# Attention stage of a three-stage kernel: the product with values turned over, its banks and the order of the work rearranged

## What was changed

The product with values has the exponentials as weights and the values as the moving operand, so that queries stand on partitions. Each block of `vb` gets four more columns, a copy of `vmask` written once, whose products are the four denominators; `osum` and its products are gone. The reciprocal is taken of 128x32 elements, the multiplication takes it broadcast over the 8 features of a head, and a transpose in 32x32 squares brings the result into the layout of `ctxT`. The queries' and keys' products go to the banks of the first half's scores. TensorE multiplies the values of the next block's first half before `contexts(k, 1)`, and both halves' scores of the next block at the end of the body; the values of the second half come behind the transposes. VectorE takes the moments between the two halves and the norm of block k + 2 behind the second `normalise`, ahead of the next softmax.

```diff
+    CW = CH + 4
...
-        vb = sb("vb", [P, 2, HC * G, CH])
+        vb = sb("vb", [P, 2, HC * G, CW])
...
-        rden = sb("rden", [P, HT])
+        rden = sb("rden", [P, HC, 4])
+        ctx_q = sb("ctx_q", [P, HT])
...
-        Vq, Vk = (V[:, 4 * i:4 * i + 4].rearrange("p c d -> p (c d)") for i in range(2))
+        Sq, Sk = (S[:, 0, 4 * i:4 * i + 4].rearrange("p c d -> p (c d)") for i in range(2))
...
-        C = ps("C", [P, 2, HT])
+        C = ps("C", [P, HC, CW])
...
@@ -1418,16 +1420,24 @@
             f_tp.give(pe)
             pe.wait_ge(w_load, 16 * NW)
 
-            def values_scores(k, hf, wv):
-                if hf:
-                    pe.wait_ge(vb_ok.sem, vb_ok.at(k, 1))
-                pe.wait_ge(qm_ok.sem, qm_ok.at(k))
-                pe.wait_ge(km_ok.sem, km_ok.at(k))
+            def values(k, hf, wv):
+                pe.wait_ge(vb_ok.sem, vb_ok.at(k, hf))
                 pe.wait_ge(x4_ok.sem, x4_ok.at(k))
                 for c in range(HC):
                     mm = pe.matmul(V[:, c], x4[:, hf * HC + c].rearrange("p j q -> p (j q)"), wv,
                                    start=True, stop=True)
                 mm.then_inc(v_ps.sem, 1)
+
+            def queries_keys(k, rows, wq, wk):
+                pe.wait_ge(sub_ok.sem, sub_ok.at(k - 1, 1))
+                n = rows.shape[1]
+                pe.matmul(Sq[:, 0:n], wq, rows, start=True, stop=True).then_inc(q_ps.sem, 1)
+                pe.matmul(Sk[:, 0:n], wk, rows, start=True, stop=True).then_inc(k_ps.sem, 1)
+
+            def scores(k, hf):
+                if hf == 0:
+                    pe.wait_ge(qm_ok.sem, qm_ok.at(k))
+                    pe.wait_ge(km_ok.sem, km_ok.at(k))
                 pe.wait_ge(sub_ok.sem, sub_ok.at(k - 1, hf + 1))
                 for c in range(HC):
                     mm = pe.matmul(S[:, hf, c], qm[:, hf * HC + c].rearrange("p j q -> p (j q)"),
@@ -1438,15 +1448,10 @@
                 pe.wait_ge(eT_ok.sem, eT_ok.at(k, hf + 1))
                 pe.wait_ge(vb_ok.sem, vb_ok.at(k, hf + 1))
                 pe.wait_ge(ctx_ok.sem, ctx_ok.at(k, hf))
-                for g in range(G):
-                    a = slice(32 * g, 32 * g + 32)
-                    pe.matmul(C[a, 1].rearrange("p (c q) -> p c q", q=CH), osum[:], eT[:, hf, :, g], start=True,
-                              stop=True)
                 for c in range(HC):
                     for g in range(G):
                         a = slice(32 * g, 32 * g + 32)
-                        mm = pe.matmul(C[a, 0, c * CH:(c + 1) * CH], vb[:, hf, c * G + g], eT[:, hf, c, g],
-                                       start=True, stop=True)
+                        mm = pe.matmul(C[a, c], eT[:, hf, c, g], vb[:, hf, c * G + g], start=True, stop=True)
                 mm.then_inc(av_ps.sem, 1)
 
             def project(k, hf, wo):
@@ -1454,9 +1459,7 @@
                 pe.matmul(TB[:, 0:HT], wo, ctxT[:, hf], start=True, stop=True).then_inc(o_ps.sem, 1)
 
             def body(k, p, kk):
-                k1, n = k + 1, 1 - p
-                if has_main(kk):
-                    values_scores(k, 1, w[:, 2])
+                k1 = k + 1
                 if has_front(kk):
                     pe.wait_ge(xn_ok.sem, xn_ok.at(k1))
                     if has_main(kk):
@@ -1465,36 +1468,39 @@
                         mm = pe.transpose(TB[:, q * P:(q + 1) * P], xn[:, q], ident[:])
                     mm.then_inc(tp.sem, 1)
                 if has_main(kk):
+                    values(k, 1, w[:, 2])
                     contexts(k, 0)
                 if has_front(kk):
                     pe.wait_ge(xnT_ok.sem, xnT_ok.at(k1))
-                    if has_main(kk):
-                        pe.wait_ge(vb_ok.sem, vb_ok.at(k, 2))
-                    pe.matmul(Vq, w[:, 0], chunk_of(xnT, k1), start=True, stop=True).then_inc(q_ps.sem, 1)
-                    pe.matmul(Vk, w[:, 1], chunk_of(xnT, k1), start=True, stop=True).then_inc(k_ps.sem, 1)
+                    queries_keys(k1, chunk_of(xnT, k1), w[:, 0], w[:, 1])
                 if has_main(kk):
                     if not has_front(kk):
                         pe.wait_ge(ch_ok.sem, ch_ok.at(k, 0))
                     project(k, 0, w[:, 3])
+                if has_front(kk):
+                    values(k1, 0, w[:, 2])
+                if has_main(kk):
                     contexts(k, 1)
                 if has_front(kk):
-                    values_scores(k1, 0, w[:, 2])
+                    scores(k1, 0)
                 if has_main(kk):
                     pe.wait_ge(ch_ok.sem, ch_ok.at(k, 1))
                     project(k, 1, w[:, 3])
+                if has_front(kk):
+                    scores(k1, 1)
 
...
             act.wait_ge(power_ok, 2)
+            act.activation(vb[:, :, :, CH:].rearrange("p h c j -> p (h c) j"),
+                           vmask[:].unsqueeze(1).broadcast_to([P, 2 * HC * G, 4]), ACT.Copy)
...
                 for j in range(4):
-                    ins = act.activation(qm[:, 0:nc_, j], Vq[:, 0:nc_ * CH].rearrange("p (c q) -> p c q", q=CH),
+                    ins = act.activation(qm[:, 0:nc_, j], Sq[:, 0:nc_ * CH].rearrange("p (c q) -> p c q", q=CH),
                                          ACT.Copy, scale=jmask[:, j:j + 1])
...
             def body(k, p, kk):
                 if has_main(kk):
                     exponentials(k, 0)
-                    values(k, 1)
                 if has_front(kk):
                     k1 = k + 1
                     act.wait_ge(tp.sem, tp.at(k1))
                     act.activation(chunk_of(xnT, k1), TB[:], ACT.Copy).then_inc(xnT_ok.sem, 1)
                 if has_main(kk):
+                    values(k, 1)
                     exponentials(k, 1)
                 if has_front(kk):
                     queries_keys(k1, 2 * HC)
@@ -1600,9 +1608,13 @@
...
             def normalise(k, hf):
                 v.wait_ge(av_ps.sem, av_ps.at(k, hf + 1))
-                v.reciprocal(rden[:], C[:, 1]).then_inc(rd_ok.sem, 1)
+                v.reciprocal(rden[:], C[:, :, CH:]).then_inc(rd_ok.sem, 1)
                 v.wait_ge(rd_ok.sem, rd_ok.at(k, hf + 1))
-                v.tensor_tensor(ctxT[:, hf], C[:, 0], rden[:], ALU.mult).then_inc(ctx_ok.sem, 1)
+                v.tensor_tensor(ctx_q[:].rearrange("p (c j e) -> p c j e", j=4, e=8),
+                                C[:, :, 0:CH].rearrange("p c (j e) -> p c j e", e=8),
+                                rden[:].unsqueeze(3).broadcast_to([P, HC, 4, 8]), ALU.mult).then_inc(nm_ok.sem, 1)
+                v.wait_ge(nm_ok.sem, nm_ok.at(k, hf + 1))
+                v.transpose(ctxT[:, hf], ctx_q[:]).then_inc(ctx_ok.sem, 1)
 
...
             def body(k, p, kk):
-                k1, n = k + 1, 1 - p
-                if has_front(kk):
-                    front_norm(k1, n)
+                k1, k2 = k + 1, k + 2
                 if has_main(kk):
                     turn(k, 0)
                     softmax_in(k, 1)
                     normalise(k, 0)
+                if has_sum(kk):
+                    front_moments(k2)
+                if has_main(kk):
                     turn(k, 1)
                     residual(k, p, 0)
                     normalise(k, 1)
                 if has_sum(kk):
-                    front_moments(k + 2)
+                    front_norm(k2)
                 if has_front(kk):
                     softmax_in(k1, 0)
                 if has_main(kk):
```

More of the change, by code:

```diff
@@ L1232, in attention_phase @@
         vmask = sb("vmask", [P, 4])
-        osum = sb("osum", [P, CH])
         bmask = sb("bmask", [P, CH])
@@ L1294, in attention_phase @@
         rd_ok = cnt("rd_ok", 2)
+        nm_ok = cnt("nm_ok", 2)
         ctx_ok = cnt("ctx_ok", 2, 1)
@@ L1310, in attention_phase @@
         loads = [(w[:], "attn_w"), (wt[:], "tern_w"), (ident[:], "ident"), (ones[:], "ones"), (jmask[:], "jmask"),
-                 (vmask[:], "vmask"), (osum[:], "osum"), (bmask[:], "bmask")]
+                 (vmask[:], "vmask"), (bmask[:], "bmask")]
         NW = len(loads)
@@ L1490, in _ @@
             pe.wait_ge(means_ok, 1)
-            pe.matmul(Vq[:, 0:HT], w[:, 4], means[:], start=True, stop=True).then_inc(q_ps.sem, 1)
-            pe.matmul(Vk[:, 0:HT], w[:, 5], means[:], start=True, stop=True).then_inc(k_ps.sem, 1)
+            queries_keys(K, means[:], w[:, 4], w[:, 5])
             pe.wait_ge(consts, 1)
@@ L1496, in _ @@
             pe.matmul(C[:, 0, 0:1], ones[:], tern[:, 0:1], start=True, stop=True).then_inc(wsum, 1)
-            values_scores(K, 0, w[:, 6])
+            values(K, 0, w[:, 6])
+            scores(K, 0)
             pe.wait_ge(consts, 2)
@@ L1546, in queries_keys @@
                     a = slice(32 * g, 32 * g + 32)
-                    ins = act.activation(km[a, 0:nc_, g], Vk[a, 0:nc_ * CH].rearrange("p (c q) -> p c q", q=CH),
+                    ins = act.activation(km[a, 0:nc_, g], Sk[a, 0:nc_ * CH].rearrange("p (c q) -> p c q", q=CH),
                                          ACT.Copy)
```

(3 more changed lines are left out.)

## What the kernel has to compute

```python
def _mha_residual(x, Wq, Wk, Wv, Wo, num_heads):      # x: [..., 32, 128], hd = 8
    q = (x @ Wq).reshape(*lead, S, num_heads, hd)
    k = (x @ Wk).reshape(*lead, S, num_heads, hd)
    v = (x @ Wv).reshape(*lead, S, num_heads, hd)
    scores = jnp.einsum('...qhe,...khe->...hqk', q, k) * scale
    attn = jax.nn.softmax(scores, axis=-1)
    ctx = jnp.einsum('...hqk,...khe->...qhe', attn, v)
    return x + ctx.reshape(*lead, S, D) @ Wo
...
x = x + s * g                     # first layer: scan and experts
xn = _layernorm(x, axis=-1)
chunks = xn.reshape(B, nC, 32, D)
chunks = _mha_residual(chunks, Wq_l, Wk_l, Wv_l, Wo_l, 16)
summaries = chunks.mean(axis=2)
global_ctx = _mha_residual(summaries, Wq_g, Wk_g, Wv_g, Wo_g, 16)
s = (chunks + global_ctx[:, :, None, :]).reshape(B, S, D)
g = silu(xn @ (w_ternary * scale).T)
x = x + s * g
```

## Baseline

| what | value |
|---|---|
| profiled execution's own time | 1846.92 us |
| its span | 1845.1 us |
| busy share of the span | PE 83%, DVE 79%, ACT 64%, POOL 59% |
| 1600 to 1640 us, in the attention loop: busy of 40 us | PE 30.05, DVE 34.10, ACT 23.05, POOL 15.11; granted clock 0.96 |
| 1680 to 1720 us, in the attention loop: busy of 40 us | PE 30.95, DVE 33.77, ACT 22.79, POOL 14.70; granted clock 0.91 |
| 1760 to 1800 us, end of the loop and start of the global attention | PE 23.41, DVE 21.80, ACT 11.82, POOL 1.04; granted clock 0.71 |
| DVE waits of 1600 to 1700 us, all for scores (L1590 for L1433) | 9.6 us in 5 waits, the longest 3.8 |

### One profiled run, no edit

How to read it: one execution, slowest core, us unless ns; L and a number is a source line. 1 busy time by engine, 2 the same in 40 slices (tenths; PEclk the granted TensorE clock), 3 DMA queues, 4 the chain that set the end, 5 groups by cost and what they waited for, 6 DMA issues and landing times. The chain is left out here.

```text
span 1845.1 us, 33311 instructions
## 1 busy us (share of the span) xinstructions
PE 1522.8 (83%) x10392; PEld 916.8 (50%) x10392; DVE 1463.3 (79%) x2711; ACT 1173.9 (64%) x1916; POOL 1093.5 (59%) x724
## 2 busy tenths in 40 slices
PE   4998899998888877888888888888888477787866
PEld 2444444444444434555555555555555266665652
DVE  4788888787888756888889888888889378788757
ACT  3556555555556537888788887888888355555534
POOL 3555555555555537878878787787878433333300
PEclk8999989999999996888788887888878698989978
DMA  4555555666555578555565555555555312121002
GB/s 133 158 172 155 171 155 169 177 186 194 181 154 164 153 227 170 137 138 145 139 152 137 136 146 141 149 137 143 144 143 132 111 50 68 45 60 54 2 1 91
DMA packets 275110, 245.50 MB, mean 133 GB/s; under 512 B 22832, under 2 KB 245040, under 8 KB 274992
## 3 DMA queue, kind: packets, MB, share of 16 engines
q1 hardware_dynamic: 274992, 244.05, 48.3%
HBM read 159.56 MB, written 84.41 MB: 132 GB/s over the span
## 5 line engine op out<-in xcount | busy, mean ns | idle before, releaser
L991 POOL TENSOR_TENSOR s_z<-s_a,s_dtb 128x1024 f32<-128x1024 f32 x256 | 596.3, 2364 | 8.4 <-DMA s_dtb<-dt 8.4
L1016 PE MATMUL s_U<-s_dtx,s_bd 32*128 32x256 f32 x2048 | 334.1, 449 | 103.5 <-DVE s_h L1182 71.4
L328 POOL TENSOR_TENSOR m_hid<-m_hb,m_cb 128x512 f32<-128x512 f32 x128 | 201.6, 1575 | 277.9 <-DVE m_hb L681 277.9
L1167 DVE TENSOR_TENSOR s_a<-s_h,s_dA 128x512 f32<-128x512 f32 x512 | 326.8, 679 | 34.0 <-ACT s_dA L1106 33.2
L1016 PEld LDWEIGHTS s_U<-s_dtx,s_bd 32*128 32x128 f32 x2048 | 198.9, 207 | 209.9 <-DVE s_h L1182 121.3
L1106 ACT ACTIVATE s_dA<-s_z 128x512 f32<-128x512 f32 x512 | 286.3, 592 | 11.9 <-DVE s_a L1167 6.1
L1182 DVE TENSOR_TENSOR s_h<-s_a,s_U 128x512 f32<-128x512 f32 x460 | 293.3, 677 | 0.0
L1098 ACT ACTIVATE s_z<-s_z 128x1024 f32<-128x1024 f32 x256 | 267.0, 1043 | 5.2 <-POOL s_z L991 5.2
L550 ACT ACTIVATE m_sl<-m_gu 128x512 f32<-128x512 f32 x144 | 85.7, 595 | 226.0 <-PE m_gu L386 225.7
L1060 PE MATMUL s_Y<-s_h,s_cd 128*32 128x256 f32 x2048 | 187.0, 529 | 0.2 <-DVE s_h L1182 0.2
L385 PE MATMUL m_gu<-m_xnT,m_gate_w 128*128 128x512 f32 x288 | 160.2, 640 | 0.0
(11 more groups left out here) (180 smaller groups left out, 2728.5 us busy)
## 6 DMA issues: line engine op xcount, KB each, us to landing
m_cb<-cs SPq DMA_DIRECT2D x64, 512.0 KB, 8.4
bcd<-m_bcd SPq DMA_DIRECT2D x32, 1024.0 KB, 12.0
s_dtb<-dt SPq DMA_DIRECT2D x256, 128.0 KB, 2.9
s_dtx<-dtx SPq DMA_DIRECT2D x128, 128.0 KB, 3.0
s_bd<-bcd SPq DMA_DIRECT2D x128, 128.0 KB, 3.1
s_cd<-bcd SPq DMA_DIRECT2D x256, 64.0 KB, 2.9
G<-m_G SPq DMA_DIRECT2D x16, 512.0 KB, 3.0
xc<-m_xc SPq DMA_DIRECT2D x16, 512.0 KB, 11.7
```

What stands on the lines that cost most here:

```text
L328: pool.tensor_tensor(hid[:, s], hb[:, s], cb[:, p, j], ALU.mult).then_inc(hid_ok.sem, 1)
L991: pool.tensor_tensor(z[:, t % ZR].rearrange("p (n d) -> p n d", n=4), a16[:], dtb[:, j % RING, t % 4].unsqueeze(1).broadcast_to([P, 4, DI] ...
L1016: mm = pe.matmul(U[:, t % 2, n // 2, n % 2 * DI:(n % 2 + 1) * DI], bd[r, s, q, n % 2 * P:(n % 2 + 1) * P], dtx[r, s, q], start=True, stop= ...
L1167: v.tensor_tensor(a[:, at], h[:, (t - 1) % HR, at], dA[:, at], ALU.mult).then_inc(v_ok.sem, 1)
```

## Measured

The edit saved 3.2% of the run time.

The changed kernel takes 1788.1 us (median of 4 runs, 1787.34 to 1788.69) against 1846.93 us before (4 runs, 1845.08 to 1847.97): ratio 0.9678, 95% interval 0.9666 to 0.969, so 58.8 us less. The forecast was 1807, range 1793 to 1824; the kernel is faster than the range allows.

The account below looks back on a forecast made before the run. A chain through three engines, none full, was taken to bound the attention block. Saving 2.2 to 2.4 us a block, 37 us in all, plus about 3 us in the global pass: 1846.9 - 40 = 1807 us, range 1793 to 1824.

Parts of the forecast that it names:

- What bounds the loop before: Attention loop, 16 blocks of 18.9 us: no engine is full, a chain through three of them closes each round.
- Values and norm leave the chain: Attention block: values (1.9 us) and norm (1.3) leave the chain, which falls about 3.0 us to 15.3 at full clock.
- VectorE has to fit in: Attention block: VectorE loses 2.2 of 15.5 us; reciprocal from 1.75 to about 0.3, new transpose costs about 0.35.
- Where the clock falls TensorE binds: Attention block: TensorE, then 85% busy, binds at once where the clock falls; 0.8 us a block given back.
- The strongest way to the other side: Denser TensorE work draws the clock to 0.71: block 19 us, kernel about 1852; slower by over 0.2%, chance 0.03.
- The global pass gains 3 us: Global attention's single pass: about 3 us gained by its reciprocal, its products with ones and its values moved ahead.

## Afterwards

### Why the change brought more than was predicted

The change took 58.8 us off the kernel, and 40 were forecast. The main cause of the gain is that the new order of the work, together with the small reciprocals, shortens the block of the attention loop: 18.3 us at full clock before, 15.8 after, over 16 blocks about 40 of the 58.8 us. About 10 more in the loop are TensorE's clock, which fell in ten of the 16 blocks before and in none of the loop's blocks up to 1720 us after. The lead-in to the first softmax gave 4.4 us and the global pass 4.6. The new order with the old product took 1815.7 us (31.6 less than before, a block of 17.3 us), the new product in the old order 1865.9 (18.6 more, as the clock fell in each block), both together 1788.1: the small reciprocals are worth 27.6 us behind the new order. The main cause of the miss is the clock, for which the forecast had set time aside. By stretches the 19 us of the miss are 12.8 in the loop (49.8 against 37), 4.4 in the lead-in (against nothing) and 1.6 in the global pass (4.6 against 3).

- What bounds the loop before (a chain of exponential, masks, values, scores, two softmaxes and the norm, no engine full): right. With the new product and reciprocals alone, VectorE was busy 25.3 of 40 us and waited 6.5 us a block for scores. When TensorE was given seven more products a block whose result nobody reads, so that its clock stayed at 1.00, that kernel's block was 17.83 us, against 18.28 of the old product with four such products: 1.9 us less of VectorE's work brought under half a microsecond.
- Values and norm leave the chain, which falls by 3.0 us to 15.3: right. Where nothing else bound, with GpSimd's sums moved behind the norm, the block took 15.05 us. With the norm alone put back in front of the transpose, the quiet block was 16.3.
- VectorE has to fit in, and loses 2.2 us a block: the term was a little too large, and one was missing. The reciprocal costs 0.35 us (0.3 forecast) and the new transpose 0.45 (0.35), so the loss is 2 x (1.75 - 0.35 - 0.45) = 1.9. The norm, 1.3 us in the forecast, takes 2.91 in its new place, beside GpSimd's sums of the next rows, so that VectorE closes the block at 15.8 and not the chain at 15.05. With the sums held back until the norm was done the norm took 1.08 us and the kernel 1777.5, so this cost 10.6 us. One of the norm's four operations took 0.30 to 0.34 us in that kernel, and up to 1.37 in the changed one, where a sum takes 1.27. The Trainium skill, page "SBUF — State Buffer", section "SBUF: two separate sides", says that a VectorE operation in a two-port mode and a GpSimd operation need the same pair of ports, and that whichever starts first holds it for its whole instruction while the other is blocked. The 1.37 against 0.34 us agree with that; that the norm runs in a two-port mode is not shown by a row.
- Where the clock falls TensorE binds, "I give back 0.8 us a block for that": this is the step that failed, and it had the wrong sign. The prediction kept the 0.7 us a block that the falls added before and put 0.8 on top, so that its block was 16.5 to 16.7 us where its own chain was 15.3. The granted clock was 1.00 from 1480 to 1720 us instead, and the mean block was 15.68. So the 1.2 to 1.4 us a block set aside for the clock, 19 to 22 us in all, came to nothing; the stretched norm took 10.6 of them back.
- The strongest way to the other side, a clock of 0.71 by denser work: did not occur, and is the reverse of what the runs show. (Its sum does not come out either: 19 us a block instead of 18.9 gives 1846 to 1849 us, not 1852.) TensorE with four more products a block in the old kernel took 12.2 us less; TensorE with less to do (the products with ones gone, the order old) ran the values at 1.2 GHz in each block, 0.84 in the mean, and took 18.6 us more; seven products of filling there brought 1.00 and 40.1 us back. What comes ahead of a fall is a stretch with little work: in that kernel two small products and a wait of 2.55 us between the keys' product and the values, with the norm put back a wait of 2.3 to 2.9 us ahead of the transposes. The new order puts the values of the next block into the first and takes the norm out of the second. The Trainium skill, page "TensorE: Matmul & The Clock Gate", section "What's actually happening", says that the throttled state is the default and activity releases it. The runs agree: the filling took the granted clock from 0.84 to 1.00. In the prediction this rule would have been a way to a faster kernel than forecast.
- The global pass gains 3 us: measured 4.6. The values' product there ran at the low clock, 3.75 us, between the key masks and the scores. It still runs at the low clock, 3.42 us, but starts beside the masks, so that the scores start 1.2 us after the masks and not 3.7. The reciprocal gives 1.4 more.
- Not in the sum: the lead-in, 4.4 us. The first block's values (3.55 us at the low clock) stood between the key masks and the scores there too, and left; about 0.9 us is that the first rows arrived and were summed sooner.

What stays open: why the clock fell in some blocks and not in others. The rows ahead of the old kernel's ten falls look like those of its other blocks; with the norm put back the same wait ahead of the transposes brought a fall in 8 of 15 blocks, and with the new order and the old product a wait of 2.21 us brought one in 2 of 13. So a stretch with little work is what the falls have in common, and filling it ends them, but no run shows what decides in the single block. The split of the loop's 49.8 us into 40 for the shorter block (16 x 2.5) and 10 for the clock is worked out from block lengths; the 12.2 us that the filling gave the old kernel are of the same size, but no run of the changed kernel separates the two. The values' move was not run by itself either: that it is worth about 2 us a block is an estimate from the quiet blocks, 18.3 before and 16.3 with the norm put back, which hold the new product as well.

### What to carry to other kernels

Find the chain that closes a loop's round before counting an engine's saving: 1.9 us a block off VectorE went with a kernel 18.6 us slower in the old order, where the clock fell, and were worth 27.6 us in the new one. Look at where TensorE has little to do between two bursts, as its clock can fall there; taking small products away in such a stretch can cost more than they did, and moving independent work in gives the clock back. When a VectorE operation is moved, look at what GpSimd does at its new place.

### What the runs showed of the hardware that was not expected

- Less work on TensorE made it slower: in the old order, without the products with ones (1.3 us a block) and with the small reciprocals, the same 16 records of the values took 3.75 us in each block, where they take 1.95 at the full clock.
- Four 128x128 operations of VectorE with a scalar for each row took 1.08 us alone and 2.91 us beside sums of two tensors on GpSimd, whose own time (1.27 us each) did not change. A single one took up to 1.37 us instead of 0.34.
- The reciprocal took 1.75 us for 128x256 and 0.35 for 128x32, eight times fewer elements in a fifth of the time. The product with the exponentials as weights and 36 moving columns took 0.77 us for 64 records, that with the values as weights and 32 columns 0.74.
